# Second-half output rows in the banks of z2, with z2 copied to SBUF by ScalarE and waits tile by tile

**Profiler page.** The page is one execution under the profiler, slowest core; times in us unless marked ns, Lnnn a source line. Parts: engine busy times, 40 slices in busy tenths (PEclk is TensorE's granted clock), DMA queues, the critical chain, the costliest instruction groups (busy, mean ns, idle before and its releaser), DMA issues. The chain is left out here.

```text
span 2590.5 us, 33890 instructions
## 1 busy us (share of the span) xinstructions
PE 2530.7 (98%) x11184; PEld 2081.2 (80%) x11184; DVE 1655.8 (64%) x2533; ACT 971.6 (38%) x1304; POOL 1545.1 (60%) x1481
## 2 busy tenths in 40 slices
PE   6999999999999999999999999999999999999998
PEld 5788888888778888888777888888877888888886
DVE  7556655678756555567865556666866566655577
ACT  5433333334533333334443333332544333333342
POOL 3988897710287777761048777775105877777400
PEclk9999999999999999999999999999999999999999
DMA  5222322223111111121311111113221111121220
GB/s 178 90 106 97 114 105 73 74 97 130 49 66 49 49 57 57 67 107 55 142 51 59 51 57 57 65 49 114 90 98 57 57 57 49 49 73 49 97 91 33
DMA packets 66652, 198.36 MB, mean 77 GB/s; under 512 B 8118, under 2 KB 8630, under 8 KB 60150
## 3 DMA queue, kind: packets, MB, share of 16 engines
q1 hardware_dynamic: 66550, 197.12, 21.1%
HBM read 174.03 MB, written 23.07 MB: 76 GB/s over the span
## 5 line engine op out<-in xcount | busy, mean ns | idle before, releaser
L479 POOL TENSOR_TENSOR p_lo<-units,p_hi 128x512 fp32r<-128x512 f32 x256 | 381.1, 1509 | 330.1 <-ACT p_hi L998 330.1
L1362 DVE TENSOR_TENSOR act<-ps,act 128x512 f32<-128x512 f32 x576 | 389.9, 686 | 146.3 <-PE ps L556 132.3
L998 ACT ACTIVATE p_hi<-units 128x512 fp32r<-128x512 f32 x256 | 160.4, 628 | 646.1 <-DVE units L1368 462.1
L554 PE MATMUL ps<-p_hi,w_lo_c 128*128 128x512 f32 x1024 | 399.6, 390 | 0.0
L555 PE MATMUL ps<-p_lo,w_hi_c 128*128 128x512 f32 x1024 | 398.5, 389 | 0.0
L556 PE MATMUL ps<-p_hi,w_hi_c 128*128 128x512 f32 x1024 | 398.5, 389 | 0.0
L465 POOL TENSOR_TENSOR w_lo_a<-raw_a,w_hi_a 128x512 fp32r<-128x512 f32 (+1 forms) x256 | 294.8, 1184 | 166.1 <-ACT w_hi_a L895 165.9
L1395 DVE TENSOR_TENSOR acc<-ps,acc 128x512 f32<-128x512 f32 x480 | 311.5, 686 | 44.1 <-PE ps L556 43.5
L554 PE MATMUL ps<-z_hi,w_lo_a 128*128 128x512 f32 x768 | 302.9, 394 | 19.2 <-ACT units L963 11.7
L555 PE MATMUL ps<-z_lo,w_hi_a 128*128 128x512 f32 x768 | 301.2, 392 | 0.0
L556 PE MATMUL ps<-z_hi,w_hi_a 128*128 128x512 f32 x768 | 300.9, 392 | 0.0
(11 more groups left out here) (241 smaller groups left out, 4928.9 us busy)
## 6 DMA issues: line engine op xcount, KB each, us to landing
raw_a<-Wi_in SPq DMA_DIRECT2D x64, 512.0 KB, 3.2
raw_b<-Wi_in SPq DMA_DIRECT2D x64, 512.0 KB, 3.2
raw_c<-Wo_in SPq DMA_DIRECT2D x64, 512.0 KB, 3.6
wide<-g_in SPq DMA_DIRECT2D x8, 1024.0 KB, 5.9
w_hi_a<-pre_hi SPq DMA_DIRECT2D x8, 1024.0 KB, 4.8
w_lo_a<-pre_lo SPq DMA_DIRECT2D x8, 1024.0 KB, 6.9
w_hi_b<-pre_hi SPq DMA_DIRECT2D x8, 1024.0 KB, 4.7
w_lo_b<-pre_lo SPq DMA_DIRECT2D x8, 1024.0 KB, 6.9
```

The costliest lines, as they stand in the source:

```text
L479: pool.tensor_tensor(p_lo[:, i, :], units[:, i, :], p_hi[:, i, :].bitcast(F32), ALU.subtract).then_inc(p_lo_ready, 1)
L554: pe.matmul(dst, w[1], v[0], start=first, stop=False)
L998: act.activation(p_hi[:, tile_at, :], units[:, tile_at, :], ACT.Copy).then_inc(p_hi_ready, 1)
L1362: dve.tensor_tensor(dst, ps[:, bank, :], other, ALU.add).then_inc(sum_ready, 1)
```

**Timings so far.**

| | before |
|---|---|
| time, median of 3 runs | 2591.57 us (2589.86 to 2591.95) |
| profiled execution | 2592.36 us, span 2590.5 us |
| TensorE busy | 2530.7 us, 98% of the span |
| VectorE busy | 1655.8 us, 64% |
| GpSimd busy | 1545.1 us, 60% |
| ScalarE busy | 971.6 us, 38% |
| mean granted TensorE clock | 0.994 |

**Computes.**

```python
x = x + (x @ W0[cat] + b0[cat])
x = x + ((x @ A[lang].T) @ B[lang].T * scale + emb[lang])
# ffn(x) = (gelu(x @ wi0) * (x @ wi1)) @ wo, for the chosen expert and a shared one
x = x + (expert_out * w0 + share_out * w1)
# fourth layer, on x (called z2 in the kernel)
ctx = causal_ema(x, tau_ctx)
wg = sigmoid(concat(x, ctx) @ Wg.T + bg)
mod = 0.5 + sigmoid(gelu(x @ Wn1.T + bn1) @ Wn2.T + bn2)
temporal = sum_d blend_w[d] * causal_ema(x * wg * mod[d], tau[d])
u = gelu(x @ Wsoma.T + bsoma) * sigmoid(temporal @ Wtemp.T + btemp)
out = u @ Wout.T
x = x + ((out - mean(out)) / sqrt(var(out) + 1e-5) * gamma + beta)
```

**Change tried.** The output rows of a block's second half go to the banks 0 to 3. For that ScalarE copies each of the four turned z2 rows from these banks to SBUF (row_copy), and the layer norm of the second half reads z2 from there. The up products of the next block no longer wait for the scaling of the rows. In ScalarE's and VectorE's order the high and low parts of the sums T are spread between the arriving category tiles, with the copies in between. TensorE waits for the low parts of the temporal tiles and of u one at a time. VectorE does the first half's layer norm ahead of the last trace, and GpSimd in a block's first quad combines the second up weight ahead of the rest of the first. Declared new is the semaphore z2_copied.

```diff
-        ROW_BANK = ((4, 5, 6, 7), (5, 6, 7, 4))
+        ROW_BANK = ((4, 5, 6, 7), (0, 1, 2, 3))
...
-                    sp.wait_ge(z2_turned, blk * HV + 1)
+                    sp.wait_ge(z2_turned, blk * (HV * TT) + TT)
...
                 def quad(q, side):
+                    first = isinstance(q, int) and q == 0
                     if not (isinstance(q, int) and q == NQ - 1):
                         combine(0, blk, q + 1)
-                    if not (isinstance(q, int) and q == 0):
+                    if first:
+                        combine(1, blk, q + 1)
+                    else:
                         down_rest(blk, q, side)
...
                     up_rest(0, blk, q + 1)
-                    if isinstance(q, int) and q == 0:
+                    if first:
                         down_rest(blk, q, side)
-                    combine(1, blk, q + 1)
+                    else:
+                        combine(1, blk, q + 1)
...
-                def row_free(i):
-                    if not (isinstance(blk, int) and blk == 0):
-                        pe.wait_ge(scaled_ready, blk * (HV * TT) - TT + i)
-
                 pe.wait_ge(up_split, n + 1)
                 if first:
                     pe.wait_ge(z_ready, blk * (HV * KT) + HV * KT)
                     pe.wait_ge(t_sum_ready, blk * 8 + 2)
-                    row_free(1)
                     pe.wait_ge(z_lo_ready, blk + 1)
...
                 if first:
-                    row_free(2)
-                    pe.wait_ge(t_lo_ready, blk * 10 + 5)
+                    pe.wait_ge(t_lo_ready, blk * 10 + 8)
...
                 product(X1, s, S2, lambda k: t_parts(T2, k))
-                if first:
-                    row_free(3)
-                    pe.wait_ge(t_lo_ready, blk * 10 + 7)
-                else:
+                if not first:
                     pe.wait_ge(sum_ready, n * SUMS)
                 product(X2, s, S3, lambda k: t_parts(T3, k))
-                if first:
-                    row_free(4)
                 product(X3, s, S1, lambda k: t_parts(T1, k))
                 pe.wait_ge(first_copied, n + 1)
                 product(X0, s, A12, lambda k: zed(2 + k, 0))
                 if first:
-                    pe.wait_ge(t_lo_ready, blk * 10 + 8)
+                    pe.wait_ge(t_lo_ready, blk * 10 + 9)
...
-                    pe.wait_ge(tp_lo_ready, per_tile + (h + 1) * KT)
                     for m in range(KT):
...
                         for k in range(KT):
+                            if m == 0:
+                                pe.wait_ge(tp_lo_ready, per_tile + (h * KT + k + 1))
                             mm = three(ps[:, TEMP_BANK[h] + m, :], weight(0, k, m), zed(k, h), first=(k == 0), last=(k == KT - 1))
...
                     for i in range(TT):
                         for k in range(KT):
                             mm = pe.transpose(ps[:, Z2_BANK + i, k * P:(k + 1) * P], tile(acc[:, 0], k, h)[:, i * P:(i + 1) * P], ident[:, :])
-                    mm.then_inc(z2_turned, 1)
+                        mm.then_inc(z2_turned, 1)
...
-                    pe.wait_ge(u_lo_ready, per_tile + (h + 1) * KT)
                     for i in range(TT):
                         if h == 0:
                             pe.wait_ge(temp_tanh, per_tile + KT)
-                        elif nxt:
-                            pe.wait_ge(z_ready, per_tile + (HV * KT + KT + (i + 1) % KT + 1))
-                            pe.wait_ge(t_sum_ready, blk * 8 + 8 + (2, 4, 7, 7)[i])
+                        else:
+                            pe.wait_ge(z2_copied, blk * TT + i + 1)
                         u_hi, u_lo = ((c_hi, c_lo), (p_hi, p_lo))[h]
                         for k in range(KT):
+                            if i == 0:
+                                pe.wait_ge(u_lo_ready, per_tile + (h * KT + k + 1))
...
+            def z_part(m, blk):
+                act.wait_ge(z_ready, blk * (HV * KT) + KT + m + 1)
+                act.activation(tile(z_hi, m, 1), tile(acc[:, 1], m, 1), ACT.Copy).then_inc(t_hi_ready, 1)
+
             def early_combos(blk):
                 combo_part(T1, 0, blk)
                 combo_part(T1, 1, blk)
+
+            def mid_combos(blk):
                 combo_part(T4, 0, blk)
-
-            def late_combos(blk):
-                for j, k in ((T2, 0), (T2, 1), (T3, 0), (T3, 1), (T4, 1)):
+                z_part(2, blk)
+
+            def late_combos(blk, copy=lambda i: None):
+                copy(0)
+                for j, k in ((T2, 0), (T3, 0), (T3, 1)):
                     combo_part(j, k, blk)
-                for m in (2, 3):
-                    act.wait_ge(z_ready, blk * (HV * KT) + KT + m + 1)
-                    act.activation(tile(z_hi, m, 1), tile(acc[:, 1], m, 1), ACT.Copy).then_inc(t_hi_ready, 1)
+                copy(1)
+                for j, k in ((T2, 1), (T4, 1)):
+                    combo_part(j, k, blk)
+                copy(2)
+                z_part(3, blk)
+                copy(3)
...
+                def row_copy(i):
+                    act.wait_ge(z2_turned, blk * (HV * TT) + TT + i + 1)
+                    act.wait_ge(stored[i], blk * (HV * ONE_DMA) + ONE_DMA)
+                    act.activation(wide[:, CTX_IN + i, :], ps[:, Z2_BANK + i, :], ACT.Copy).then_inc(z2_copied, 1)
...
-                for m in range(1, KT):
+                for m in range(1, KT - 1):
                     temporal_part(1, m)
                 if nxt:
                     act.wait_ge(ln_in_done, blk * (HV * TT) + TT)
                     x_hi(1, blk + 1)
-                z2_beta(1)
-                if nxt:
-                    z_tiles(0, blk + 1)
+                    z2_beta(1)
+                    z_tiles(0, blk + 1, range(3))
+                    temporal_part(1, KT - 1)
+                    z_tiles(0, blk + 1, range(3, KT))
                     z_parts(blk + 1)
+                else:
+                    temporal_part(1, KT - 1)
+                    z2_beta(1)
...
-                    z_tiles(1, blk + 1, range(KT), u_waits=per_tile + KT)
+                    z_tiles(1, blk + 1, range(2), u_waits=per_tile + KT)
                     early_combos(blk + 1)
-                    late_combos(blk + 1)
+                    z_tiles(1, blk + 1, range(2, 3), u_waits=per_tile + KT)
+                    mid_combos(blk + 1)
+                    z_tiles(1, blk + 1, range(3, KT), u_waits=per_tile + KT)
+                    late_combos(blk + 1, row_copy)
+                else:
+                    for i in range(TT):
+                        row_copy(i)
...
                 new(T1, 0, 0, z(0, 0))
                 arrived(1)
                 new(T1, 1, 1, z(1, 0))
+                low((T1, 0), (T1, 1))
                 arrived(2)
                 new(T3, 0, 2, z(0, 1))
                 new(T2, 0, 2, t_sum(T1, 0), 2)
                 last_sum(0, 4)
-                low((T1, 0), (T1, 1))
+                low((T4, 0),)
+                z_low(2)
                 arrived(3)
...
-                low((T4, 0), (T2, 0), (T2, 1), (T3, 0), (T3, 1), (T4, 1))
-                for m in (2, 3):
-                    z_low(m)
+                low((T2, 0), (T3, 0), (T3, 1), (T2, 1), (T4, 1))
+                z_low(3)
                 for i in range(TT):
                     norm(i)
...
                     if h:
-                        dve.wait_ge(stored[i], blk * (HV * ONE_DMA) + ONE_DMA)
+                        dve.wait_ge(z2_copied, blk * TT + i + 1)
                     elif nxt:
                         dve.wait_ge(x_lo_ready, blk * HV + (HV + 1))
-                    dve.scalar_tensor_tensor(wide[:, CTX_IN + i, :], act2[:, i % 2, :], rstd[:, i % 2, :], ps[:, Z2_BANK + i, :],
+                    dve.scalar_tensor_tensor(wide[:, CTX_IN + i, :], act2[:, i % 2, :], rstd[:, i % 2, :],
+                                             wide[:, CTX_IN + i, :] if h else ps[:, Z2_BANK + i, :],
                                              ALU.mult, ALU.add).then_inc(result_ready, 1)
...
-                traces(1, 3, lambda: temporal_rest(1, 2))
                 if nxt:
                     x_lo(0, blk + 1)
-                    layer_norm(0, 0)
+                    for i in range(TT):
+                        layer_norm(0, i)
+                    traces(1, 3, lambda: temporal_rest(1, 2))
                     temporal_rest(1, 3)
-                    for i in range(1, TT):
-                        layer_norm(0, i)
                     x_lo(1, blk + 1)
                 else:
+                    traces(1, 3, lambda: temporal_rest(1, 2))
                     temporal_rest(1, 3)
                     for i in range(TT):
                         layer_norm(0, i)
```

More of the change, by code:

```diff
@@ L168, in build @@
         t_sum_ready, t_hi_ready, t_lo_ready = sem("t_sum_ready"), sem("t_hi_ready"), sem("t_lo_ready")
-        z2_turned = sem("z2_turned")
+        z2_turned, z2_copied = sem("z2_turned"), sem("z2_copied")
         gelu_ready, p_ready = sem("gelu_ready"), sem("p_ready")
```

(3 more changed lines are left out.)

**After the run.** The kernel now needs 1.0% less time.

The changed kernel takes 2564.31 us, the median of 4 runs (2563.82 to 2565.61), beside 2591.76 us (2589.86 to 2592.03) for the kernel before: ratio 0.9896, 95% interval 0.9879 to 0.9914. That is 27.5 us less, inside the range given, where the sum had said 19.5 us less. The profiled execution spans 2562.0 us in place of 2590.5, and the mean granted clock of TensorE is 0.998 in place of 0.994.

A forecast was written before the change was run, and what follows sets the result against it. TensorE, busy 98% of the span, was taken to bound the kernel; -10.7 (row scaling) - 5.3 ("issue") - 8 (first copy) + 2 (copies) + 2.5 (block 0) = -19.5 us, to 2572 us, range 2562 to 2584 us.

The forecast's parts named there:

- The first copy of the second quad: In a block's second quad, TensorE's waits behind ScalarE's first copy total 11.7 us; 8 us of them would go.
- Its reason: GpSimd makes low parts late; the new order fills its 1.81 us idle gap, and earlier norms let it start earlier.
- That only TensorE's waits can be won: Whole kernel: TensorE is busy 98% of the span, so only its waits can be shortened.
- First half's layer norms ahead of the last trace, and waits tile by tile: Block boundaries: earlier norms remove about 1.7 us before category(0), three times; finer waits remove the 5.3 us "issue" before out_rows(0).
- The low parts of u in the last block: Before out_rows(0): waiting tile by tile for u's low parts removes the 5.3 us "issue" in all four blocks, the last included.
- The new banks for the second half's output rows: First up products after each of three boundaries: 1.8 us behind row scaling goes; four added ScalarE copies cost about 2 us.
- Block 0: In block 0 the T2 product waits for all T2 and T3 parts, lengthening its 5.3 us wait by perhaps 2.5 us.

**Why the prediction was right in its direction and short in its sum.**

The main cause of the 27.5 us is GpSimd's order in a block's first quad, the first of the 16 steps of the feed-forward stage, where GpSimd now combines the second up weight ahead of other work: alone on the kernel before it gave 15.5 us, and taken out of the changed kernel it cost 16.9 us. It removes four waits of 2.9 us on TensorE (11.7 us) and the half clock that followed each of them (about 7 us, measured by filling the waits with matmuls whose result is overwritten), less some new waits. The rest of the change gave 9.9 us when run without that order.

The measured time is 7.7 us below the sum. The half clock, for which the sum had no term, is about as much, 7 to 8 us. The other misses below go both ways, so that the time still came out inside the range is partly luck.

- **The first copy of the second quad: mis-sized.** TensorE waited there for ScalarE to copy the first up product out of PSUM, and the prediction counted 8 of the 11.7 us as won. All four waits went, and with them a cost that the sum had no term for: some 40 matmuls at a pitch of 0.427 us in place of 0.227 us, 8 us by the trace. Against this stand new waits for the low parts of the first up weight, 1.65 us at the first boundary between blocks and 1.4 us at the third. The former is put down to VectorE by the profile, yet the sum that this product waits for, the fifth of its pass, is made by 710.3 us, while GpSimd's four pieces that start at 707.21 end at 712.58 us, and TensorE goes on at 712.72 us.
- **Its reason: named wrongly in part.** The prediction said that GpSimd makes low parts late, and that it would also start earlier because the norms end earlier. ScalarE's first copy stood in its queue behind the split of the second up weight, and that split waited 2.62 us for GpSimd's combine of that weight. Earlier norms did not shorten it: with the rest of the change and GpSimd's old order the waits were again 2.9 us each, 11.6 us in all.
- **That only TensorE's waits can be won: wrong.** The prediction took this from TensorE being busy 98% of the span, but its busy time itself fell by 13.1 us with the same 11184 matmuls. TensorE idled 2.85 to 2.98 us in each of the four waits and then ran at half the granted clock, 1.2 in place of 2.4 GHz; with the waits filled it stayed at the upper level, and the kernel before took 7.0 us less. The Trainium skill, page "TensorE: Matmul & The Clock Gate", section "Wait — 56ns, not 53.3ns?", gives 426.7 ns between starts of 512-column matmuls at 1.2 GHz and 215.7 ns at 2.4 GHz. The trace agrees on the first with 0.427 us; on the second it shows 0.227 us in this kernel, and the measurement decides.
- **First half's layer norms ahead of the last trace, and waits tile by tile: right at the three boundaries.** The prediction took about 1.7 us and 1.3 us at each. From the transposes that turn the first half of z2 into rows to those of the second half, TensorE's stretch fell from 49.16 to 45.50 us, and by 3.3 us at the other two boundaries, 10.3 us in all. It is as short with GpSimd's old order or with the old banks (45.5 to 46.0 us), and stays at 49.2 us with GpSimd's order alone. That the change without GpSimd's order gained nearly the same, 9.9 us, is partly chance: block 0 lost 2.8 us there, and the half clock after its four waits lasted 26 matmuls in place of 41.
- **The low parts of u in the last block: wrong.** The prediction counted 1.3 us for waiting tile by tile in all four blocks. In the last, temporal(1), the second half's product ahead of its output rows, still waits for a normalized row, as the norms are not moved there, and that wait grew from 1.6 to 3.1 us: the two sets of transposes are 28.03 us apart before and 28.04 us after.
- **The new banks for the second half's output rows: right that their waits go, wrong that it counts.** The waits behind row scaling in the up products, 1.8 us a boundary, went, but out_rows(1), the output rows of the second half, now waits 1.6 us at each boundary, 4.8 us in all, for the first copy of z2. With the banks and the copies undone the kernel took 2565.15 us, against 2564.31 us. The prediction had allowed a few tenths of a us, for the second row, and as much for temporal(1), about 2 us in all; temporal(1) waits 0.35 us at two boundaries, and it is the first row that waits. ScalarE's timeline of the changed kernel shows why:

```profile
678.54 0.63 ACT L871 ACTIVATE t_hi<-acc 128x512 fp32r<-128x512 f32 x1 [2.96 <-DVE acc L1283]
679.08 0.61 ACT L875 ACTIVATE z_hi<-acc 128x512 fp32r<-128x512 f32 x1
679.60 0.67 ACT L860 ACTIVATE acc<-ps,c_col 128x512 f32<-128x512 f32 x1
680.17 0.59 ACT L1138 ACTIVATE wide<-ps 128x512 f32<-128x512 f32 x1
```

  The first transposes of z2 start at 677.36 us. The copy (last line) is queued behind the high part of a sum T (first line), which waits 2.96 us for VectorE's sum, and two more instructions. TensorE is released at 680.86 us, and the profile calls that wait "issue".
- **Block 0: right in size.** The wait for the low parts of the sums T grew from 5.3 to 8.1 us, where 2.5 us more had been expected.

By terms, from traces and runs: GpSimd's order 15.5 us, the stretch between the z2 transposes 10.3 us, the banks about nothing, block 0 a loss of 2.8 us; together about 23 us. No run here accounts for the remaining 4 or so of the 27.5 us.

**What to carry to other kernels.**

When TensorE waits for a copy of another engine, look at what stands ahead of that copy in that engine's queue, and then at what that one waits for: here two engines back, an order on GpSimd, which has no part in the copy, set the wait. Look at the pitch of the matmuls behind each wait as well; a wait of 2.9 us cost another 1.4 to 2.8 us after it (7 to 14 matmuls, 0.2 us each), which no list of waits shows. Moving results to other banks moves the wait to whatever empties those banks, so price the new copy by its place in the queue and not by its 0.6 us.

**What the runs showed of the hardware.**

The granted clock of TensorE fell to half after waits of only 2.9 us, in the kernel before and in the change without GpSimd's order, and stayed there for 6 to 14 matmuls, not the same number each time. Waits of 1.4 to 1.7 us in the changed kernel were followed by none at half clock. The wait of 3.1 us in the last block was followed by the full clock in the changed kernel, and by 7 or 8 matmuls at half clock with GpSimd's order undone and with the banks undone (a window of the latter, at 0.83):

```profile
2530.00:2540.00 10.00, 9.51 (x35) 7.69 (x36) 9.05 (x19) 1.92 (x3) 1.65 (x3) 0.83 0.28 105
```

So a wait of about 3 us may or may not cost a second time, and 12 added matmuls in each of the four waits, whose result is overwritten, made the kernel before 7.0 us faster.
